# A cross-attention and 4-bit FFN kernel: written step lists, a split-pass context product, a context turned by DMA and a 128x8 power for the norms

## What was changed

The slots are gone: each engine has one flat list of steps for the first step of the pipeline, one for the second, and one for all others. The order of TensorE's list in the third case is new (below). The context product is made of split single passes, in two pairs of key chunks of 256 columns each; both factors are split, so that VectorE subtracts the high part of the turned exp(k) (`lo_k`), and ScalarE and GpSimd split the turned context (`hi_ct`, `lo_ct`). The turned context is a second input, transposed by the host, and loaded by DMA into `cx` after the plain context has been split. The sums of squares are taken from one row, written to DRAM, read back as 128x8, raised to the power -0.5 on GpSimd, written to DRAM and read back broadcast to 128x1024. LayerNorm's scaling moves from VectorE to ScalarE. The FFN's bias is loaded by DMA for each batch. The weights come transposed from the host and are unpacked without being turned on TensorE.

```diff
-                    for c in (2 * p, 2 * p + 1):
-                        mm = pe.matmul(ob[:], cT[:, c, :], kT[:, c, :], start=(c == 0), stop=(c == NC - 1))
+                        for c in (2 * p, 2 * p + 1):
+                            mm = three_passes(pe, ob[:, pair * QUART:(pair + 1) * QUART], cT_hi[:, c, :], cT_lo[:, c, :],
+                                              kT_hi[:, c, :], kT_lo[:, c, :], c == 0, c == NC - 1)
...
-                            turn_rows("cT", cx, (i - 5,))
...
+                def ld_ct(d):
+                        wait(sp, c_lo_done, 1, t, d, 1)
+                        sp.dma_start(cx[:].rearrange("p (c k) -> p c k", c=NC),
+                                     ct_d[bass.ds(value((t + d) * N), N), :].rearrange("(c p) k -> p c k", p=P)
...
+                        nc.scalar.copy(cT_hi[:], cx[:].rearrange("p (c k) -> p c k", c=NC)).then_inc(cT_hi_done, 1)
...
+                        nc.gpsimd.tensor_tensor(cT_lo[:], cx[:].rearrange("p (c k) -> p c k", c=NC), cT_hi[:],
...
+                def lo_k(j, half, d):
+                        nc.vector.tensor_tensor(kT_lo[at], bank_of(t, "kT", 2 * j + half, d)[:].rearrange("p (c k) -> p c k", c=4),
+                                                kT_hi[at], ALU.subtract).then_inc(taken["kT"], 1)
...
-                        nc.scalar.activation(nrm[:], nrm[:], ACT.Sqrt).then_inc(norm_done, 1)
...
-                        nc.scalar.activation(r0[:], nrm[:], ACT.Ln).then_inc(ln_done, 1)
...
-                        nc.scalar.activation(r0[:], r0[:], ACT.Exp, scale=-1.0).then_inc(r0_done, 1)
...
+                        nc.scalar.copy(nrm[0:1, halves(half)], bank_of(t, "ss", half, d)[0:1, :]).then_inc(taken["ss"], 1)
...
+                        sp.dma_start(ss_d.rearrange("(o n) -> o n", o=1), nrm[0:1, :]).then_inc(ss_out, 16)
...
+                        sp.dma_start(ss8[:], ss_d.rearrange("(p k) -> p k", p=P)).then_inc(ss_in, 16)
...
+                        nc.gpsimd.tensor_tensor(ss8[:], ss8[:], pow_half[:], ALU.pow).then_inc(rn_done, 1)
...
+                        sp.dma_start(rn_d.rearrange("(p k) -> p k", p=P), ss8[:]).then_inc(rn_out, 16)
...
+                        sp.dma_start(nrm[:], rn_d.rearrange("(o n) -> o n", o=1).to_broadcast([P, N])).then_inc(rn_loaded, 16)
...
+                    m_part(1, 3, 0)
+                    squares(0, -1)
+                    turn_q(0, 0)
+                    a_part(0)
+                    out_half(1, -1)
+                    ffn(1, -2)
+                    k_log(0, 1)
...
+                    m_part(0, 0, 1)
+                    m_part(0, 1, 1)
+                    m_part(0, 2, 1)
+                    m_part(0, 3, 1)
+                    turn_k(2, 0, 1)
+                    k_log(3, 1)
+                    q_log(0, 1)
+                    turn_k(2, 1, 1)
+                    turn_q(5, 0)
+                    out_half(0, 0)
...
```

More of the change, by code:

```diff
@@ L38 @@
 HALF = N // 2
+QUART = HID // 2
 OUT, GROUP = 1024, 64
@@ L42, with build @@
 NORM_MIN = 1e-12
[L43 to L57, removed]
-UNITS = 2 * OUT // P
[L60 to L85, removed]
+W_STEP = 2.0 / 15.0
+UNITS = 2 * OUT // P
+PAIRS = UNITS // 2
+T_ORDER = (
[3 rows of a table added]
+T_EDGE = {
[7 rows of a table added]
+}
+PER = {"qT": 8, "ss": 2, "kT": 8, "xT": 2}
+TURNS = [(w, n, t + d) for t in range(-1, B + 3) for w, n, d in T_EDGE.get(t, T_ORDER) if 0 <= t + d < B]
+TURN_AT = {job: k for k, job in enumerate(TURNS)}
+STEADY = 6
+def build(nc, x, ctx_in, ctx_t, wq_t, wk_t, wv, wo_t, bo, g, q4_t, scale_t, f_bias, out):
     x_d = x.rearrange("b c n -> (b c) n")
     c_d = ctx_in.rearrange("b c n -> (b c) n")
+    ct_d = ctx_t.rearrange("b n c -> (b n) c")
     out_d = out.rearrange("b c n -> (b c) n")
-    q4_d = w_q4.rearrange("(a p g) j -> a p (g j)", p=P, g=NG)
-    scale_d = w_scale.rearrange("(a p g) o -> p a (g o)", p=P, g=NG)
+    bias_row = f_bias.rearrange("(a n) -> a n", a=1)
+    ss_d = nc.dram_tensor("ss_rows", (N,), F32, kind="Internal").ap()
+    rn_d = nc.dram_tensor("rn_rows", (N,), F32, kind="Internal").ap()
     with ExitStack() as stack:
@@ L189, in wait, with until @@
+        def until(eng, semaphore, value):
+            if not isinstance(value, int) or value > 0:
+                eng.wait_ge(semaphore, value)
         def wait(eng, semaphore, per, t, delay, n):
@@ L193, in wait, with y_bank, bank_of, pipeline @@
             until(eng, semaphore, t * per + (delay * per + n))
[L195 to L216, removed]
         def live(t, delay):
             return not isinstance(t, int) or 0 <= t + delay < B
-        def pipeline(eng, iteration, first):
-            for t in range(first, 3):
+        def y_bank(batch, half):
+            return kl[:, 0:HALF] if half and isinstance(batch, int) and batch == B - 1 else yb[:]
+        def bank_of(t, what, n, d):
+            return tb[TURN_AT[what, n, (t if isinstance(t, int) else STEADY) + d] % 2]
+        def pipeline(eng, iteration):
+            for t in range(-1, 3):
                 iteration(t)
@@ L227, in pipeline, with w_at, halves, heads @@
                 iteration(t)
-            for t in range(B - 2, B + 2):
+            for t in range(B - 2, B + 3):
                 iteration(t)
-        def load_unit(eng, u):
-            at = slice(256 * (u % 2), 256 * (u % 2) + 256)
-            eng.dma_start(q4_i[u % 4], q4_d[u // 2, :, at]).then_inc(q4_loaded[u % 4], 16)
+        def w_at(u):
+            k, half, odd = u // 4, u // 2 % 2, u % 2
+            return (slice(None), 2 * k + odd, slice(half * HALF, (half + 1) * HALF))
+        def halves(half):
+            return slice(half * HALF, (half + 1) * HALF)
+        def heads(ap):
+            return ap.rearrange("p (h d) -> p h d", h=HEADS)
         def three_passes(pe, dst, w_hi, w_lo, m_hi, m_lo, start, stop):
@@ L278, in iteration, with rows @@
-                if live(t, 2):
-                    until(sp, turned["cT"], c_turned)
-                    sp.dma_start(cx[:], c_d[bass.ds(row[2], P), :]).then_inc(ctx_loaded, 16)
-                if live(t, -2):
-                    until(sp, result, done)
-                    sp.dma_start(out_d[bass.ds(row[-2], P), :], x1b[:]).then_inc(stored, 16)
-            for t in (-1, 0, 1, 2):
-                iteration(t)
-            with sp.Fori(3, B - 2) as t:
-                iteration(t)
-            for t in range(B - 2, B + 2):
-                iteration(t)
+                def rows(d):
+                    return bass.ds(value((t + d) * P), P)
@@ new lines, in ld_xa, with ld_xr @@
+                def ld_xa(d):
+                    if live(t, d):
+                        wait(sp, xn_lo_done, 2, t, d - 1, 2)
+                        sp.dma_start(xa[:], x_d[rows(d), :]).then_inc(x_loaded, 16)
+                def ld_xr(d):
+                    if live(t, d):
+                        if isinstance(t, int) and t + d == 0:
+                            sp.wait_ge(w_bits, 2 * PAIRS)
+                        wait(sp, x1b_done, 1, t, d - 1, 1)
+                        wait(sp, xn1_done, 1, t, d - 1, 1)
+                        sp.dma_start(xr[:], x_d[rows(d), :]).then_inc(res_loaded, 16)
@@ new lines, in ld_bias, with store @@
+                def ld_bias(d):
+                    if live(t, d):
+                        if isinstance(t, int) and t + d == 0:
+                            sp.wait_ge(w_bits, 2 * PAIRS)
+                        wait(sp, stored, 16, t, d - 1, 16)
+                        sp.dma_start(x1b[:], bias_row.to_broadcast([P, OUT])).then_inc(bias_loaded, 16)
+                def store(d):
+                    if live(t, d):
+                        wait(sp, result, 2, t, d, 2)
+                        sp.dma_start(out_d[rows(d), :], x1b[:]).then_inc(stored, 16)
@@ new lines, in rn_store, with rn_load @@
+                def rn_store(d):
+                    if live(t, d):
+                        wait(sp, rn_done, 1, t, d, 1)
+                        sp.dma_start(rn_d.rearrange("(p k) -> p k", p=P), ss8[:]).then_inc(rn_out, 16)
+                def rn_load(d):
+                    if live(t, d):
+                        wait(sp, rn_out, 16, t, d, 16)
+                        sp.dma_start(nrm[:], rn_d.rearrange("(o n) -> o n", o=1).to_broadcast([P, N])).then_inc(rn_loaded, 16)
+                if isinstance(t, int) and t == -1:
+                    ld_pair(0)
+                    ld_xr(-1)
+                    ld_ct(1)
+                    ld_pair(1)
+                    ld_pair(2)
+                    ld_pair(3)
+                    ld_pair(4)
+                    ss_load(-1)
+                    ld_pair(5)
+                    ss_store(-1)
+                elif isinstance(t, int) and t == 0:
+                    ld_pair(6)
+                    ld_pair(7)
+                    ld_bias(-2)
+                    ld_c(1)
+                    rn_load(-2)
+                    store(-3)
+                    ld_ct(1)
+                    ld_xa(1)
+                    ss_store(-1)
```

(252 more changed lines are left out.)

1387 lines of the change are left out of this document (807 added, 580 removed), and 10 rows, old and new, of tables (T_EDGE, T_ORDER).

## What the kernel has to compute

```python
def xattn(q, k, v, Wq, Wk, Wv, Wo, bo, g):          # q = layernorm(x); k = v = ctx
    qh = einsum('bcn,oc->bon', q, Wq).reshape(b, 8, 64, n)
    kh = einsum('bcn,oc->bon', k, Wk).reshape(b, 8, 64, n)
    vh = einsum('bcn,oc->bon', v, Wv).reshape(b, 8, 64, n)
    qh = softmax(qh, axis=-2) * 64 ** -0.5
    kh = softmax(kh, axis=-1)
    context = einsum('bhdn,bhen->bhde', kh, vh)
    out = einsum('bhde,bhdn->bhen', context, qh).reshape(b, 512, n)
    out = einsum('bcn,oc->bon', out, Wo) + bo
    norm = maximum(sqrt(sum(out * out, axis=1)), 1e-12)
    return out / norm * g * sqrt(128)
def ffn(x, q4, scale, bias):                        # low and high 4 bits interleaved
    w = unpack(q4) / 15 * (2 * scale) - scale       # 1024 x 1024, groups of 64
    return einsum('bsi,oi->bso', x, w) + bias
x = x + xattn(layernorm(x), ctx, ctx, ...)
x = x + ffn(layernorm(x), q4, scale, bias)
```

## Where the time went without the edit

| | |
|---|---|
| time, median of 3 (lowest to highest) | 1575.33 us (1572.93 to 1575.63) |
| profiled execution: its time, its span | 1574.48 us, 1572.8 us |
| busy TensorE, VectorE, ScalarE, GpSimd | 96%, 81%, 66%, 53% |
| chain that ended last, by engine | PE 78%, DVE 8%, ACT 5%, POOL 4%, issue 4%, DMA 1% |

### Profiler output for the unedited kernel

One profiled execution on the slowest core, in us unless ns is written; L12 is line 12 of the kernel. 1 busy time (PEld: TensorE's weight loads), 2 busy tenths in 40 slices (PEclk: granted clock), 3 DMA queues, 4 the chain that ended last, 5 costly groups with the idle time before them and its releaser, 6 DMA issues.

```text
span 1572.8 us, 24679 instructions
## 1 busy us (share of the span) xinstructions
PE 1502.0 (96%) x7644; PEld 1136.6 (72%) x7644; DVE 1276.2 (81%) x2125; ACT 1043.2 (66%) x1686; POOL 828.1 (53%) x689
## 2 busy tenths in 40 slices
PE   5688999999999999999999999999999999999987
PEld 4456777777777777777777777777777777777765
DVE  6768888888888888888888888888888888888873
ACT  4357776666777666777666677766667776666752
POOL 3444555565455555555555555555554555565440
PEclk9999999999999999999999999999999999999999
DMA  4110011111111111111111111111111011111001
GB/s 115 34 40 28 28 55 40 53 53 40 45 35 53 40 53 53 40 40 40 53 40 53 53 40 40 40 53 40 53 53 40 27 53 41 53 53 44 23 27 41
DMA packets 23958, 71.13 MB, mean 45 GB/s; under 512 B 3712, under 2 KB 7296, under 8 KB 23936
## 3 DMA queue, kind: packets, MB, share of 16 engines
q1 hardware_dynamic: 22208, 69.28, 12.8%
q10 hardware_dynamic: 1728, 1.57, 0.4%
HBM read 54.07 MB, written 16.78 MB: 45 GB/s over the span
## 4 chain that ended last, share of the span: by engine, by line
PE 78%; DVE 8%; ACT 5%; POOL 4%; issue 4%; DMA 1%; SPq 0%; POOLq 0%; DVEq 0%
PE ob L396 12%; PE tb L349 6%; PE tb L340 6%; PE yb L236 6%; PE yb L238 6%; PE yb L237 6%; PE kl L236 3%; PE kl L238 3%; PE kl L237 3%; PE ob L238 3%; PE ob L236 3%; PE ql L238 3%; PE ql L236 3%; PE ql L237 3%; PE ob L237 3%
## 5 line engine op out<-in xcount | busy, mean ns | idle before, releaser
L878 POOL TENSOR_TENSOR qs<-qs,q_rz 128x512 f32<-128x512 f32 x256 | 267.8, 1046 | 392.6 <-DVE q_rz L722 391.9
L536 ACT ACTIVATE qs<-qs 128x512 f32<-128x512 f32 x256 | 162.7, 635 | 226.1 <-DVE qs L712 225.5
L531 ACT CAST qT_hi<-tb 128x512 fp32r<-128x512 f32 x256 | 150.7, 589 | 155.9 <-PE tb L340 155.9
L396 PE MATMUL ob<-kT,cT 128*128 128x512 f32 x512 | 240.3, 593 | 0.8 <-ACT o L565 0.8
L236 PE MATMUL yb<-wT_hi,xT_hi 128*128 128x512 f32 x504 | 219.8, 436 | 1.3 <-DVE x1b L752 0.8
L238 PE MATMUL yb<-wT_hi,xT_lo 128*128 128x512 f32 x504 | 200.3, 397 | 0.0
L237 PE MATMUL yb<-wT_lo,xT_hi 128*128 128x512 f32 x504 | 198.7, 394 | 0.0
L732 DVE TENSOR_REDUCE k_nmax<-kl 128x1 f32<-128x1024 f32 x128 | 155.8, 1217 | 44.3 <-PE kl L238 44.3
L712 DVE TENSOR_TENSOR qs<-ql,q_max 128x512 f32<-128x512 f32 x256 | 176.3, 689 | 0.0
L727 DVE TENSOR_TENSOR qT_lo<-tb,qT_hi 128x512 fp32r<-128x512 f32 x256 | 171.4, 670 | 3.9 <-ACT qT_hi L531 3.9
L718 DVE TENSOR_REDUCE q_rz<-qs 128x8 f32<-128x512 f32 x256 | 172.1, 672 | 2.8 <-ACT qs L536 2.7
(11 more groups left out here) (113 smaller groups left out, 3395.0 us busy)
## 6 DMA issues: line engine op xcount, KB each, us to landing
cx<-in_ctx_dram SPq DMA_DIRECT2D x32, 512.0 KB, 3.3
xa<-in_x_dram SPq DMA_DIRECT2D x32, 512.0 KB, 3.3
xr<-in_x_dram SPq DMA_DIRECT2D x32, 512.0 KB, 3.3
out_dram<-x1b SPq DMA_DIRECT2D x32, 512.0 KB, 2.6
xr<-in_L_ffn_weight_q_dram ACTq DMA_DIRECT2D x12, 128.0 KB, 2.1
bias_bc<-in_L_ffn_bias_dram SPq DMA_DIRECT2D x1, 512.0 KB, 4.9
xr<-in_L_ffn_weight_q_dram SPq DMA_DIRECT2D x4, 128.0 KB, 5.7
kT<-in_L_xattn_Wk_dram SPq DMA_DIRECT2D x1, 256.0 KB, 3.0
```

Source lines behind the costliest of these rows:

```text
L396: mm = pe.matmul(ob[:], cT[:, c, :], kT[:, c, :], start=(c == 0), stop=(c == NC - 1))
L536: nc.scalar.activation(qs[:, i % 4, :], qs[:, i % 4, :], ACT.Exp).then_inc(q_exp, 1)
L878: nc.gpsimd.tensor_tensor(v, v, q_rz[:, i % 4, :].unsqueeze(2).to_broadcast([P, HEADS, DH]), ALU.mult).then_inc(q_scaled, 1)
```

## Measured

New time over old: 0.9376, so faster.

The kernel went from 1574.49 us to 1476.47 us (medians of 4 runs each, the ones after from 1473.13 to 1477.57). The ratio is 0.9376, 95% interval 0.9364 to 0.9387: 98 us, or 6.2%, faster. The profiled execution has a span of 1475.3 us.

A forecast was written before the change was run, and what follows sets the result against it. TensorE was taken to bound the kernel: 1575 us, less 54 (1.7 us a batch over 32 batches), less 10 for the start, plus 16 for waits, gave about 1527 us, range 1490 to 1582.

The forecast's parts named there:

- TensorE bounds the kernel: Mid-span batch: TensorE busy for 45.91 of 46.20 us, VectorE for 38.60 and ScalarE for 32.23, so TensorE's cost per batch counts.
- the allowance of 0.5 us a batch for waits: New list: keys' copy close to its product, norm crossing DRAM four times; waits add 0.5 us a batch, 16 us.
- the start: First slices, TensorE half idle: weights that need no turning should give some 10 us.
- The product: Context product on TensorE: 48 passes of 256 columns at 0.13 us, 6.2 us a batch, against 6.9 us before.
- fp32 among the passes: TensorE in each batch: having no fp32 among the passes saves another 0.3 us.
- The context's turns: TensorE in each batch: dropping the two turns of the context saves 0.9 us.
- Key turns in halves: TensorE in each batch: key turns torn into halves give back 0.2 us of the saving.
- The way to the slower side: Context product: unhidden weight loads space passes 0.19 us, product 9.1 us, waits 1 us a batch, about 1605 us; slower 0.18.

## Looking back

### Why the prediction was wrong in size

The prediction was 1527 us, between 1490 and 1582; 1476.47 us was measured. The direction was right, and so was the mechanism as far as it went: TensorE bounds the kernel, and the change takes work from it. The step that failed is the allowance of 0.5 us a batch for waits under the new order: TensorE waits for nothing in mid-span. Smaller terms, the start above all, erred the same way.

The main cause of the 98 us: a batch needs 43.62 us instead of 46.13 us, 2.51 us less. That is 78 us over the 31 batches from the first `a_part` on TensorE to the last; the start gave another 25 us, and the end took 5.4 us back. A batch is shorter since TensorE has 2.0 us less to do in it (a cheaper context product and no turns of the context) and is now busy without a gap. Both halves are needed. With the same two savings in the old slots a batch took 45.24 us and the kernel 1546.85 us: only 0.89 us arrived, and TensorE was idle for 1.35 us a batch; the other 1.62 us came with the rest of the change. In the new lists the price of the product counts in full: with the fp32 product put back a batch took 44.77 us and the kernel 1510.98 us.

Point by point:

- **The allowance for waits failed; it is the largest error.** The prediction added 0.5 us a batch, 16 us, because steps that depend on each other stood close together in the new list and the norm crosses DRAM four times. TensorE in fact waits for nothing in mid-span, and an old wait of 0.3 us for the squares' rest (the low part of the squares, made on GpSimd), which was in the profile, is gone too, 0.36 us with the change around it: 0.86 us a batch on the wrong side, 27 us.
- **The product was mis-sized.** A pass of 256 columns was put at 0.13 us, half of 0.23 us and something for a fixed part. It starts every 0.12 us: 5.71 us a batch instead of 6.2 us, and 1.14 us saved. The prediction had 0.7 us for the product and 0.3 us for fp32 among the passes, so this is 0.14 us a batch too little, 4.5 us. No row shows the 0.3 us: the 6.9 us for the old product ran to the second pass behind its group, so the late passes were in it already. That this term made up for most of the error in the price of a pass is luck.
- **The context's turns** were put at 0.9 us a batch and cost 0.88 us.
- **Key turns in halves** were said to cost 0.2 us a batch of the saving. They cost nothing: a second group of turns right behind a first starts 0.44 us after it and not 0.35 us, so the extra was paid within the old pairs as well. This is 6 us over 32 batches.
- **The start** was put at 10 us. By the fourth batch the lead was 32.6 us, 7.5 us of them at the steady rate, so the start gave 25 us; the end took 5.4 us back. Of these the norm's longer way is some 2.3 us (from the last sums of squares to the product with the norm 10.1 us, 7.8 us before). The reason that was given for the start, weights that need no turning, is not the cause: with their turns alone left out of the old kernel the fourth batch came 1.7 us sooner. TensorE was idle for 44.9 us before the fourth batch in the old kernel and for 24.2 us in the new, but what took this idle time away stays open. With VectorE's work on the weights 5 us lighter besides, the fourth batch came 4.7 us sooner in all and the kernel took 1569.7 us; that work was to be 16 us lighter, so this decides nothing.
- **The way to the slower side**, a weight load that can't hide behind 256 columns, does not exist here: the loads run on while passes start every 0.12 us, and TensorE is full. The 1605 us stated for it were also added up wrong: a product of 9.1 us, less 1.0 us for the other terms, with 1 us of waits and 10 us off for the start, gives about 1635 us; the waits were left out.
- **That the norm and VectorE's load decide** was a rival explanation of why the new lists run full, and falls: a 128x1024 step put back on VectorE in the new lists left a batch at 43.62 us, and the norm's Newton step taken out of the old slots, with the two savings in them, brought about 0.3 us in most batches.

With 4 us of small pieces, these errors (27, 4.5, 6 and, for start and end together, 10 us) make up the 51 us between 1527 and 1476 us.

Why the feared waits did not come can be read from two places. The steps of the keys do stand close, but not too close: the last rest of the keys is ready 0.72 us before the product that needs it begins (timelines of the changed kernel):

```profile
721.02 0.64 DVE L968 TENSOR_TENSOR kT_lo<-tb,kT_hi 128x512 fp32r<-128x512 f32 x1
```
```profile
722.38 0.36 PE L215 MATMUL ob<-kT_hi,cT_hi 128*128 128x256 f32 x1
```

The norm's way through DRAM costs TensorE no wait in mid-span. At the end of the kernel, where no other batch covers it, it stands on the chain that ended last and takes 9.5 us, from the row's way out to the broadcast's landing:

```profile
1438.33 1.19 DMA ss_rows<-nrm
1439.54 1.50 DMA ss<-ss_rows
1441.31 1.67 POOL ss L1340
1442.99 1.38 DMA rn_rows<-ss
1444.39 3.43 DMA nrm<-rn_rows
```

What lets the lists run without a gap is shown only in part; that it is their order is argued. In the old slots with the two savings, a round of waits goes through the load of `x`, its statistics early in VectorE's order, ScalarE's squares, their split on GpSimd and `squares` early in TensorE's order. In the lists those statistics are the 28th of VectorE's 64 steps, and VectorE does not wait for that load. LayerNorm's scaling on ScalarE and the lighter load on ScalarE (30.85 us a batch for 32.23 us), which came with the lists, were not tried alone, and neither was the order.

### What to carry to other kernels

When one engine is full, price a change by its start-to-start times on that engine; then ask whether the order passes the saving on. A kernel whose slots were laid out for 46 us can hide a second limit at 45 us, as here, and it shows only when the first is lowered: follow a round of the pipeline through single buffers and in-order lists. And don't charge a new order for waits only because two names stand close together in it: work out how far apart in time they will be. Here 0.72 us were enough.

### What the runs showed of the hardware

By their records, weight loads overlap one another. In the new product each is recorded with 0.19 us, but they start every 0.12 us (timeline of the weight loads):

```profile
722.58 0.19 PEld L217 LDWEIGHTS ob<-kT_hi,cT_lo 128*128 128x128 f32 x1
722.70 0.19 PEld L215 LDWEIGHTS ob<-kT_hi,cT_hi 128*128 128x128 f32 x1
722.82 0.19 PEld L216 LDWEIGHTS ob<-kT_lo,cT_hi 128*128 128x128 f32 x1
```

So a recorded load of 0.19 us is no floor for the distance of two passes.

An fp32 chunk of 512 columns costs 0.86 us of TensorE's time (1.72 us for two) and a split pass of as many columns 0.23 us, a ratio of 3.7; three split passes, 0.69 us, still win. The Trainium skill's page "FP8 and Floating Point Precision", section "TensorE Precision Notes", says that true FP32 takes four passes through the array; the ratio of 3.7 here is near it and a little less.

The same VectorE product of 128x1024 took 1.67 us before and 1.22 us after (tile view: count, then shortest, median and longest ns). In the kernel before:

```profile
L846 DVE TENSOR_TENSOR o<-o,nrm x6: 1670/1670/1674, 738.1 to 968.8; 128x1024 f32<-128x1024 f32 x6
```

and after:

```profile
L1016 DVE TENSOR_TENSOR o<-o,nrm x7: 1217/1217/1217, 724.0 to 985.7; 128x1024 f32<-128x1024 f32 x7
```

Before, GpSimd was in the middle of a step when the product began (timelines of the kernel before):

```profile
737.69 1.05 POOL L878 TENSOR_TENSOR qs<-qs,q_rz 128x512 f32<-128x512 f32 x1 [1.86 <-DVE q_rz L722]
```
```profile
738.15 1.67 DVE L846 TENSOR_TENSOR o<-o,nrm 128x1024 f32<-128x1024 f32 x1
```

After, GpSimd was idle from before the product until it was done (timelines of the changed kernel):

```profile
723.96 1.22 DVE L1016 TENSOR_TENSOR o<-o,nrm 128x1024 f32<-128x1024 f32 x1
```
```profile
725.26 2.40 POOL L1346 TENSOR_TENSOR xr<-o,xr 128x1024 f32<-128x1024 f32 x1 [1.72 <-DVE o L1016]
```

Before, GpSimd's step had 0.59 us to go, and VectorE's took 0.45 us longer. The Trainium skill's page "SBUF — State Buffer", section "SBUF: two separate sides", says that a VectorE step with two SBUF inputs and a GpSimd step that reads SBUF exclude each other for a whole step; the trace is in line with it, though the delay is a little shorter than what was left of GpSimd's step. The scaling of the weights on VectorE, in the run in which GpSimd got more to do, behaves the same way: it took 0.69 us where GpSimd was idle at its start or had at most 0.04 us to go, 1.41 us where one had 0.86 us to go, and 1.65 us where one had 1.10 us to go. At all three values the delay is some 0.14 us less than what was left.
